# Routing chain in PSUM banks, one-hots in six operations, and another order of the second feed-forward

## The edit

Three things are changed together.

1. The arrays of `route_choose` and `route_slots` that are read together with another SBUF array lie in PSUM banks 0 to 2, so that an operation takes one input from SBUF; exp reads and writes a bank. Some small operations go or move (`cnt`, `gk`'s copy, `tmp16`, `end`).
2. The 64 one-hot instructions become six, each over 16 tiles with broadcast inputs; the table waits for two halves.
3. In the second feed-forward the shared parts run in the order 1, 3, 2 (`TURN`), the blocks follow, and group 0 comes after them. The last four tiles (group 3) are normalised into four slots, transposed during the gate-up of group 1, into `work` (`last_xT`). Exp stands before the down of group 1 on ScalarE, the counting between gate-up and down of group 3, the table after group 2. GpSimd gathers beside the adds of group 2. Results are loaded into 8 places instead of 13 and combined in the order of groups 1, 2, 3, 0; ScalarE's output stores come after group 0's shared part. In both feed-forwards pending router products are issued ahead of the down.

```diff
-        xn_slots = [xn[:, n, :] for n in range(2)] + [work[:, 2048 + n * D:2048 + (n + 1) * D] for n in range(5)]
+        xn_slots = [xn[:, n, :] for n in range(2)] + [work[:, 2048 + n * D:2048 + (n + 1) * D] for n in range(6)]
...
-        XN_AT = [j % len(xn_slots) if j < NT else j % 2 for j in range(GT * len(LN_ORDER))]
+        XN_AT = [j % 7 if j < NT else j % 2 for j in range(GT * (len(LN_ORDER) - 1))] + [0, 1, 6, 7]
...
+        last_xT = work[:, 2048:4096].bitcast(F16).rearrange("p (c v n) -> p c v n", c=KC, v=2)
+        def halves_of(kind, g):
+            return last_xT if (kind, g) == ("f1", G - 1) else xTp[:, XT_SLOT[kind, g], :, :, :]
+        XT_SLOT = {("f0", g): g % 3 for g in range(G)} | {("a", g): 2 for g in range(G)} | {("f1", g): g for g in range(G - 1)}
...
-        SH = lambda l, g: l * G + g
+        TURN = [[0, 1, 2, 3], [1, 3, 2, 0]]
+        SH = lambda l, g: l * G + TURN[l].index(g)
+        BEFORE = [G, G - 1]
+        TILES = [[GT * g + i for g in sorted(TURN[l][:BEFORE[l]]) + TURN[l][BEFORE[l]:] for i in range(GT)] for l in range(2)]
...
-        YIN_AT = [0, 1, 2, 3, 6, 7, 4, 5] + [0, 1, 6, 7] * 2 + [t % len(yin) for t in range(NT)]
+        YIN_AT = [0, 1, 2, 3, 6, 7, 4, 5] + [0, 1, 6, 7] * 2 + [2, 6, 7, 8, 9, 10, 11, 12] * 2
...
+                if m == 0:
                     for s in range(RING):
                         sp.wait_ge(put_s[s], ring_base(l + 1, s))
-                    sp.wait_ge(zadd_s, NT * (l + 1))
+                    sp.wait_ge(zadd_s, NT * l + GT * BEFORE[l])
...
+                early = u == l * G + BEFORE[l] - 1
...
-            for g in range(G):
+            for g in TURN[1][:BEFORE[1]]:
                 shared_part(1, g)
             experts(1)
+            for g in TURN[1][BEFORE[1]:]:
+                shared_part(1, g)
...
+            last_rows = [[("f1", 3, 0)], [("f1", 3, 1), ("f1", 3, 2)], [("f1", 3, 3)], []]
+            def shared_part(l, g, beside_gate_up=(), beside_down=(), beside=None, between=None):
...
-                    for tile in share(beside_gate_up, m):
+                    for tile in beside[m] if beside else share(beside_gate_up, m):
                         copy_T(*tile)
                     if m == 2:
                         high_part(0)
                     if m < 2 * SF - 1:
                         spread(m)
                 high_part(1)
+                if between:
+                    between(l)
...
+                    if n == NT:
+                        act.wait_ge(xn_out[7], 16 * stores_from(7, range(len(XN_AT))))
...
                 act.wait_ge(lb_s, l + 1)
-                nc.scalar.activation(work[:, 0:NT * E], work[:, 0:NT * E], ACT.Exp).then_inc(ex_s, 1)
+                nc.scalar.activation(bank[0][:, 0:NT * E], bank[0][:, 0:NT * E], ACT.Exp).then_inc(ex_s, 1)
...
-            shared_part(1, 0, (), [("f1", 3, i) for i in range(GT)])
-            router_exp(1)
-            for g in range(1, G):
+            shared_part(1, 1, beside=last_rows, between=router_exp)
+            for g in TURN[1][1:BEFORE[1]]:
                 shared_part(1, g)
             experts(1)
-            for t in range(NT):
-                act.wait_ge(comb_s, NT + t + 1)
+            for g in TURN[1][BEFORE[1]:]:
+                shared_part(1, g)
...
+                    for tile in beside[m] if beside else share(beside_gate_up, m):
                         fill(*tile)
+                flush()
                 if between:
...
-                        if l and g == 0 and n % 3 == 2:
+                        if u == G and n % 3 == 2:
                             pe.wait_ge(att_s, NT)
+                        if u == 2 * G - 1 and i == 0:
+                            pe.wait_ge(yo_s, 2 * NB)
...
-                    if n % 4 == 0:
-                        pe.wait_ge(onehot_s, l * TOPK * NT + n + 4)
+                    if n % NT == 0:
+                        pe.wait_ge(onehot_s, l * TOPK + n // NT + 1)
...
-                        pe.wait_ge(zc_s, NT * (l + 1))
+                        pe.wait_ge(zc_s, NT * l + GT * BEFORE[l])
...
-            shared_part(1, 0, (), [("f1", 3, i) for i in range(GT)])
-            shared_part(1, 1)
-            prefix(1)
+            shared_part(1, 1, beside=last_rows)
+            shared_part(1, 3, between=prefix)
             shared_part(1, 2)
-            shared_part(1, 3, between=table)
+            table(1)
             experts(1)
+            shared_part(1, 0)
...
+            def combine(l, m):
+                n, t = l * NT + m, TILES[l][m]
+                if n == NT + GT * BEFORE[1]:
+                    ve.wait_ge(zadd_s, 2 * NT)
...
+            R = [bank[n][:, h * NE:(h + 1) * NE] for n in range(2) for h in range(2)]
             def route_choose(l, pieces=()):
-                lg, tmp, sc, ms = A[0], A[1], A[2], A[3]
+                lg, tmp, sc, ms = R
+                first = A[1]
                 oh = [A[4], A[5]]
                 red = s16[:, 0:16]
-                gm, gk, gt_, g1 = (A[6][:, 64 * n:64 * n + 64].rearrange("p (t j) -> p t j", j=EG) for n in range(4))
+                gm, gt_, g2, gk = (R[0][:, 64 * n:64 * n + 64].rearrange("p (t j) -> p t j", j=EG) for n in range(4))
+                g1, away = (A[6][:, 64 * n:64 * n + 64].rearrange("p (t j) -> p t j", j=EG) for n in range(2))
...
-                settle(ve.tensor_copy(gk, g1))
                 settle(ve.scalar_tensor_tensor(out=gm, in0=g1, scalar=LOW, in1=gm, op0=ALU.mult, op1=ALU.add))
-                first_max(g1, gm, gt_, red, rev4, sh4)
-                settle(ve.tensor_tensor(gk, gk, g1, ALU.add))
-                settle(ve.tensor_scalar(gk, gk, -1.0, -LOW, ALU.add, ALU.mult))
+                first_max(g2, gm, gt_, red, rev4, sh4)
+                settle(ve.tensor_tensor(gk, g2, g1, ALU.add))
+                settle(ve.tensor_scalar(away, gk, -1.0, -LOW, ALU.add, ALU.mult))
                 s64 = [P, NT * EG, E // EG]
                 settle(ve.tensor_tensor(ms.rearrange("p (a b) -> p a b", b=E // EG), sc.rearrange("p (a b) -> p a b", b=E // EG),
-                                        gk.rearrange("p t j -> p (t j)").unsqueeze(2).to_broadcast(s64), ALU.add))
+                                        away.rearrange("p t j -> p (t j)").unsqueeze(2).to_broadcast(s64), ALU.add))
...
+                    gate = bank[2][:, 16 * k:16 * k + 16]
                     settle(ve.tensor_tensor(tmp, oh[k], sc, ALU.mult))
-                    settle(ve.tensor_reduce(red, te(tmp), AX.X, ALU.add))
+                    settle(ve.tensor_reduce(gate, te(tmp), AX.X, ALU.add))
                     if k == 0:
                         settle(ve.scalar_tensor_tensor(out=ms, in0=oh[0], scalar=LOW, in1=ms, op0=ALU.mult, op1=ALU.add))
-                    settle(ve.tensor_scalar(gates[:, k, :], red, 0.5 / (WS * WS), None, ALU.mult))
+                    settle(ve.tensor_scalar(gates[:, k, :], gate, 0.5 / (WS * WS), None, ALU.mult))
                 chosen = work[:, 4480:4608].bitcast(BF16)
+                if l:
+                    ve.wait_ge(xn_out[6], 16 * stores_from(6, range(len(XN_AT))))
...
+                nblk, start = s16[:, 16:32], s16[:, 32:48]
+                cmp = A[0].rearrange("p (a b) -> p a b", b=16)
+                below = bank[2][:, 256:512].rearrange("p (a b) -> p a b", b=16)
+                slot = te(R[1])
+                parts = bank[2][:, 64:64 + TOPK * NT]
                 sh = [P, E, 16]
-                settle(ve.tensor_tensor(below, kc(C_THR, 16).unsqueeze(2).to_broadcast(sh), kc(C_THR, 16).unsqueeze(1).to_broadcast(sh), ALU.is_gt))
+                settle(ve.tensor_tensor(cmp, kc(C_THR, 16).unsqueeze(2).to_broadcast(sh), kc(C_THR, 16).unsqueeze(1).to_broadcast(sh), ALU.is_gt))
+                settle(ve.tensor_scalar(below, cmp, float(P), None, ALU.mult))
...
-                settle(ve.tensor_tensor(cmp, cnt.unsqueeze(2).to_broadcast(sh), kc(C_THR, 16).unsqueeze(1).to_broadcast(sh), ALU.is_gt))
+                settle(ve.tensor_tensor(cmp, bank[1][:, 0:E].unsqueeze(2).to_broadcast(sh), kc(C_THR, 16).unsqueeze(1).to_broadcast(sh), ALU.is_gt))
...
-                ve.tensor_tensor(end, start, nblk, ALU.add)
-                settle(ve.tensor_scalar(tmp16, start, float(P), None, ALU.mult))
                 ve.wait_ge(prefix_s, l + 1)
-                settle(ve.tensor_tensor(slot, te(bank[0][:, 0:NE]), tmp16.unsqueeze(1).to_broadcast(S3), ALU.add))
+                settle(ve.tensor_tensor(slot, te(bank[0][:, 0:NE]), start.unsqueeze(1).to_broadcast(S3), ALU.add))
...
+                    settle(ve.tensor_reduce(parts[:, k * NT:(k + 1) * NT], te(A[2]), AX.X, ALU.add))
+                settle(ve.tensor_copy(slot_i[:, :], parts))
                 ve.tensor_scalar(r_i[:, :], slot_i[:, :], P - 1, None, ALU.bitwise_and)
                 settle(ve.tensor_scalar(b_i[:, :], slot_i[:, :], 7, None, ALU.logical_shift_right))
-                ve.tensor_copy(r_f, r_i[:, :])
-                settle(ve.tensor_copy(b_f, b_i[:, :]))
```

(31 more changed lines are left out.)

38 lines of the change are left out of this document (14 added, 24 removed).

## What the kernel has to compute

```
x = x + 0.5 * ffn(layernorm(x))
x = x + attention(layernorm(x))
x = x + 0.5 * ffn(layernorm(x))

ffn(t): scores = softmax(t @ router_w + router_b) + router_bias     # 16 experts in 4 groups
        keep the 2 groups with the largest maximum, then the 2 best experts in them
        y = sum over the 2 of  score * ((silu(t@w1+b1) * (t@w2+b2)) @ w3 + b3)   # hidden 128
        z = (silu(t@sw1+sb1) * (t@sw2+sb2)) @ sw3 + sb3             # shared expert, hidden 256
        return y + z
```

## The kernel as it stood

| | before |
|---|---|
| median of 3 runs | 704.87 us |
| profiled execution | 704.12 us |
| its span | 701.8 us |
| TensorE matmul busy | 555.3 us (79% of the span) |
| VectorE busy | 502.0 us (72%) |
| ScalarE busy | 229.9 us (33%) |
| GpSimd busy | 322.9 us (46%) |
| mean granted TensorE clock | 0.924 |

### Profiler output for the unedited kernel

How to read it: one execution, slowest core, us unless ns; L and a number is a source line. 1 busy time by engine, 2 the same in 40 slices (tenths; PEclk the granted TensorE clock), 3 DMA queues, 4 the chain that set the end, 5 groups by cost and what they waited for, 6 DMA issues and landing times.

```text
span 701.8 us, 11217 instructions
## 1 busy us (share of the span) xinstructions
PE 555.3 (79%) x3677; PEld 369.1 (53%) x3716; DVE 502.0 (72%) x1129; ACT 229.9 (33%) x457; POOL 322.9 (46%) x296
## 2 busy tenths in 40 slices
PE   2576877649999999629879999887989999999700
PEld 1243333227777777415466747443337777777400
DVE  3888899985767777479796546279935777677566
ACT  1345645242233322113324525352333322333100
POOL 0453344375777775304121230434558677776300
PEclk9899998869999999859989999999999999999955
DMA  8874600034444420073110101010015454521098
GB/s 325 312 285 162 267 1 1 0 122 148 163 153 150 171 105 17 19 282 123 57 61 1 61 1 60 16 46 1 0 31 163 150 177 143 181 91 33 2 368 348
DMA packets 35555, 84.16 MB, mean 120 GB/s; under 512 B 8618, under 2 KB 8746, under 8 KB 34352
## 3 DMA queue, kind: packets, MB, share of 16 engines
q0 software_dynamic: 15040, 33.60, 14.6%
q1 hardware_dynamic: 13408, 37.13, 14.4%
q10 hardware_dynamic: 7056, 12.74, 4.8%
HBM read 61.92 MB, written 37.22 MB: 141 GB/s over the span
## 4 chain that ended last, share of the span: by engine, by line
PE 58%; DVE 19%; DMA 7%; issue 5%; ACT 4%; POOL 4%; another core or an unknown queue 3%; SPq 0%; ACTq 0%; POOLq 0%; DVEq 0%
PE bank L622 16%; PE bank L852 6%; PE bank L848 6%; PE bank L849 6%; PE bank L829 6%; DVE w L955 2%; DVE st L964 2%; DMA work<-y_d 2%; PE bank L748 2%; DMA xT<-y_d 2%; PE bank L790 2%; PE bank L782 2%; DVE x L938 2%; PE bank L867 2%
## 5 line engine op out<-in xcount | busy, mean ns | idle before, releaser
L373 POOL DMA_INDIRECT y_d<-xT,sidx x94 | 95.0, 1011 | 59.0 <-DVE xT L1194 54.0
L367 POOL DMA_INDIRECT work<-xn_d,gidx x94 | 98.1, 1044 | 37.7 <-issue 26.1
L622 PE MATMUL bank<-xT,sw 128*128 128x512 f16 x384 | 92.8, 403 | 5.8 <-ACT shared L480 3.6
L849 PE MATMUL bank<-w,xT 128*128 x376 | 88.0, 274 | 0.0
L848 PE MATMUL bank<-w,xT 128*128 x376 | 88.0, 274 | 0.0
L551 ACT ACTIVATE xT<-bank 128x128 f32<-128x128 f32 x94 | 26.1, 278 | 169.0 <-PE bank L852 169.0
L1173 DVE TENSOR_TENSOR xT<-xT,bank 128x128 f32<-128x128 f32 x94 | 27.1, 288 | 75.3 <-ACT xT L551 75.3
L342 POOL TENSOR_TENSOR rstd<-veps,mhalf 128x4 f32<-128x4 f32 x12 | 13.4, 1120 | 145.9 <-DVE veps L973 145.9
L622 PE MATMUL bank<-w,work 128*128 x282 | 76.2, 379 | 1.6
L1185 DVE TENSOR_TENSOR xT<-bank,xT 128x512 f16<-128x512 f32 x94 | 63.9, 681 | 7.5 <-ACT xT L557 7.5
L622 PEld LDWEIGHTS bank<-xT,sw 128*128 128x128 f16 x384 | 38.7, 103 | 55.2 <-issue 11.7
(11 more groups left out here) (174 smaller groups left out, 1108.4 us busy)
## 6 DMA issues: line engine op xcount, KB each, us to landing
w<-w_in SPq DMA_DIRECT2D x7, 1024.0 KB, 6.8
xT<-y_d SPq DMA_DIRECT2D x14, 512.0 KB, 8.9
xn_d<-xn ACTq DMA_DIRECT2D x22, 256.0 KB, 2.0
shared<-y_d SPq DMA_DIRECT2D x10, 512.0 KB, 4.7
x<-x_in SPq DMA_DIRECT2D x4, 1024.0 KB, 12.7
work<-y_d SPq DMA_DIRECT2D x8, 512.0 KB, 10.5
out<-x ACTq DMA_DIRECT2D x16, 256.0 KB, 5.5
w<-w_in SPq DMA_DIRECT2D x1, 3584.0 KB, 11.5
```

The lines of the kernel that those rows point to most:

```text
L367: pool.indirect_dma_start(xg[:, s, :], None, xn_d[l][:, :], bass.IndirectOffsetOnAxis(ap=gidx[:, b:b + 1], axis=0), bounds_check=last_toke ...
L373: pool.indirect_dma_start(y_d[l][:, :], bass.IndirectOffsetOnAxis(ap=sidx[:, b:b + 1], axis=0), yo[:, s, :], None, bounds_check=last_resul ...
L622: ins = pe.matmul(o, lhs(l_part), rhs(r_part), start=start and l_part + r_part == 0, stop=stop and l_part == 1)
L849: pe.matmul(o, xgT[:, r, c, 0, :], weights(c, 1), start=False, stop=False)
```

## Timing with the edit

Faster: a run takes 4.1% less time than it did.

The kernel with the change takes 675.54 us (median of 4 runs, 674.91 to 676.23) against 704.57 us for the kernel before (4 runs, 702.88 to 705.49). The ratio is 0.9591, with a 95% interval of 0.957 to 0.9612: 28.8 us less, give or take 1.5. The profiled span falls from 701.8 to 672.6 us, so 29.2 us are to be found in the two traces.

A forecast was written before the change was run, and what follows sets the result against it. Routing ahead of the blocks was taken as bound by VectorE's work in the first feed-forward and PE's order in the second; -11.5 - 17.6 + 0 (tail) = -29.1 us gave 675.8, stated as 676, range 667 to 688.

The forecast's parts named there:

- the tail: After the last expert block: no change in length, with -2 and +4 us as ends.
- the one-hots: First feed-forward: the one-hot instructions fall from 15.6 to 8.1 + 3 = 11.1 us, gaining 4.5.
- Chain and splits: First feed-forward, 71 to 107: fewer VectorE stalls beside GpSimd and a dropped copy gain 4.3 us.
- the slots: First feed-forward, 107 to 124: two small operations gone and about 2 us of stalls, gaining 3.3.
- stalls only change hands: Rival, first feed-forward: weight splits take every stall, so the gain is 6 instead of 11.5, total 681.5; chance 0.20.
- the 0.5 for a low clock: Second feed-forward: 0.5 us charged because PE's clock may be low at first after idling before the blocks.
- keeps its shape: Second feed-forward: the stretch from first gather to first gate-up stays at 7.04 us.
- The cover of the one-hots: Second feed-forward: slot arithmetic and one-hots stay hidden, done at about 490, ten us before the table asks.
- the bound of 0.06 either way: Routing chain, second feed-forward: VectorE writing a bank costs -0.06 to +0.06 us per operation, over some 32 operations.
- the rival built on a dear bank: Rival: writing a bank costs 0.06 us more per operation, 1.9 in the second feed-forward, about 2.5 in the first: 680.5; chance 0.12.
- The chain still held up: Rival: GpSimd still stalls the routing chain; 5.6 us return in the second feed-forward, about 4 in the first: 685.5; chance 0.06.
- the clock that stays low: Rival: PE's clock stays low in the second run of blocks, each taking up to twice 2.83 us: 705 and up; chance 0.04.

The follow-up runs named there:

- the numbers in a bank: The changed kernel with the row and block numbers that the one-hot comparisons read placed as f32 in a PSUM bank: 672.67 us.
- cutting the adds: The changed kernel with GpSimd's four adds of group 0's shared part behind the blocks cut to one column of 512: 675.23 us.
- the chain in SBUF: The changed kernel with the routing chain's arrays moved from PSUM banks back to SBUF, all else as changed: 685.93 us.

## Looking back

### Why the prediction was right or wrong

The predicted time, 676.0, is 0.5 us from the measured one, and the parts were expected where they are. That it is so close is luck: 2.3 us too much in the first feed-forward cancel against 1.6 too little in the second and 0.7 in the tail.

*First feed-forward, 9.2 us gained where the working had 11.5.* The term that was most mis-sized is the one-hots: "8.1 us, plus 3 for GpSimd", so 11.1; they took 13.2. (The working's own lengths, 2.3 and twice 0.95 for each half, add up to 8.4 and not 8.1; and the row it took 1.04 ns an element from gives 952 / 768 = 1.24, while the step from 256 elements in 426 ns to 768 in 952 gives 1.03, by which 2.3 is right.) GpSimd lengthened five of the six by 0.95 to 1.1 us, 5 us in all. With the numbers in a bank they take 8.4 us, and the first gate-up comes at 147.14 and 146.18 in the two kernels that have them there, where 146.5 was predicted. Counted from the chain's start, as that start moves from execution to execution, the stage takes 75.15 and 74.92 us in these two and 77.06 to 78.71 in the four without. That GpSimd is the cause of the long one-hots, and that they cost 2 to 3 us, is thereby shown. Chain and splits gave 3.0 instead of 4.3 (from 71.70 to 103.81), the second term that was mis-sized; the slots gave 3.8 instead of 3.3, the chain started 0.5 later, and from the last one-hot to the gate-up 0.6 was gained. The rival that stalls only change hands was partly true: eight splits are long now where two were (1.31 at 81.80, for one), in place of seven operations of the chain, but the stage gained more than the rival's 6. What the working did not see is the next limit, PE's gate-up of group 3, which ends 2.86 us before the last one-hot: one-hots shorter by more than that would not have moved the table, PE's part being as it was.

*Second feed-forward, 19.2 us where the working had 17.6.* The early steps came out to a tenth: logits at +15.55 (+15.5 predicted), the sum over the exp at +19.77, "chosen" at +33.7 (+33.9), PE's wait gone but for 0.22 us. The excess is small pieces behind it: counting took 1.4 us instead of 1.9 before the down began, group 3's down 6.1 instead of 6.9, and the 0.5 for a low clock was not needed. From the first gather to the gate-up, on the other hand, it took 7.79 us instead of 7.04, because that gather took 1.90 (the term "keeps its shape" missed by 0.75; the last section has the cause). The first block does run at the lower clock after PE's idle of 5.78 us, as the granted clock of three stretches shows (length, PE busy, clock, DMA share, GB/s):

```profile
496.00:499.40 3.40, 2.14 (x8) 0.50 0.38 93
499.40:502.00 2.60, 2.60 (x16) 0.58 0.40 112
502.00:510.00 8.00, 7.95 (x66) 1.00 0.59 168
```

It is 0.50 (1.2 GHz) from the first gathered rows up to the first gate-up and back at 1.00 from 502. That gate-up does take longer, 2.47 us to the transposes behind it against 1.65 before; yet the block's down starts 7.16 us after it, against 7.29 before, where PE waited 0.34 and 0.26 us for gathered rows in between. So the low clock cost nothing on balance there. The cover of the one-hots was 4.8 us (they end at 484.5, the table starts at 489.29), not ten: they took 13.2 us again for 11.1, and the table came 1.5 us sooner than worked out.

*The banks.* The operations that write a bank take 0.43 us at 128x256 (450.69), those from a bank into SBUF 0.42 (457.35), as those within SBUF do; the bound of 0.06 either way was not used up. The Trainium skill's figure in "VectorE: DVE Perf Modes", section on the TRN2 errata, by which an operation from PSUM would be an estimated 65 ns longer, is not borne out by these rows, and the rival built on a dear bank goes with it.

*The tail*, predicted unchanged, is 0.7 us shorter. The reason given (room beside transfers) is what cutting the adds showed; VectorE was nearer to the limit than the working of 692.5 to 699.5 made it look, since it now works without a gap, but the transfers end as late with shorter combines.

*The chain still held up, and the clock that stays low:* the first is refuted by the chain's operations of 0.42 to 0.43 us beside GpSimd and by the chain in SBUF (11 us), the second by the blocks' unchanged 134 us.

### What to carry to other kernels

Where VectorE runs beside GpSimd, look for operations of one shape in two lengths, and see whether the long ones start inside a GpSimd operation; moving one input of a dependent chain to PSUM took the stall away here at no cost per operation. It pays only until something else ends last; VectorE's idle time behind the chain then shows what was not paid out (5.13 us with the one-hot numbers in a bank). An operation that fuses many small ones is not immune: with two SBUF inputs five of six met GpSimd here, so put its small operand in a bank too. Count lengthened operations on the path only after asking what ends last if they go: 3.8 us of them in the tail were worth 0.3, within what the runs can tell from nothing, while the one-hots' stalls were worth about the 2.86 us that PE waited.

### What the runs showed of the hardware

Over the routing stretches of all ten traces, 128x256 f32 operations on two tensors fall into two clean groups. With at least one input from a bank they take 0.41 to 0.43 us, whether they start well inside a GpSimd operation on tensors (92 of them) or not; with both inputs in SBUF they take 0.41 to 0.48, but 0.75 to 1.49 where they start well inside one (all 18).

A stall of VectorE lasts until the GpSimd operation under way has ended: the split at 77.76 ends 0.55 us after GpSimd's product, and the others cost 0.6 to 1.1 us beside GpSimd operations of 1.2 to 1.3. It works both ways: GpSimd's adds take 1.27 us alone, and four of them beside the slot arithmetic and the one-hots took 7.25 (1.81 each), four beside the one-hots of the chain in SBUF 9.48. Not only two SBUF inputs are held: the integer operation at 114.68, with one, took 1.25 instead of 0.17, while reductions of 128x256 from SBUF took 0.41 to 0.43 us, 30 of them started inside a GpSimd operation. The Trainium skill, "SBUF — State Buffer", section "Who interferes with whom", says that whichever of VectorE and GpSimd comes first holds a shared pair of ports for its whole instruction, that a VectorE instruction with two SBUF inputs, or a copy, cast or tensor_scalar in a two-port mode, contends for it, and that a reduction never does on trn2; the numbers above agree in all three.

The first gather of the second run took 1.90 us in the change and 1.11 in other kernels. GpSimd's idle time before it is not the reason, as two kernels have 1.11 or 1.12 after the same 6.06 us. VectorE's operation on two SBUF arrays beside it is; the change, then the kernel with short adds in the tail:

```profile
491.57 0.96 DVE L1202 TENSOR_TENSOR work<-keep,s 128x768 f32<-128x768 f32 x1
491.62 1.90 POOL L376 DMA_INDIRECT work<-xn_d,gidx  x1 [6.06 <-DVE gidx L1194]
...
493.03 1.03 DVE L1203 TENSOR_TENSOR work<-keep,s 128x768 f32<-128x768 f32 x1
493.07 1.11 POOL L377 DMA_INDIRECT work<-xn_d,gidx  x1 [6.06 <-DVE gidx L1195]
```

In the change the gather ends 0.99 us after VectorE's operation, which kept its 0.96; it waited for it. In the other kernel VectorE's operation is the one that is held, by 0.07 us, so the gather came first. The same holds for every first gather of the ten traces: those of 1.77 to 2.03 us begin inside that operation and end 0.99 to 1.15 us after it; those of 1.11 to 1.28 begin when no operation of VectorE on two SBUF arrays holds them up. Which of the two comes first, when they start within 0.05 us of each other, varied between kernels with the same code up to there, and it moves the first gate-up by 0.6 to 0.8 us. A kernel that keeps that operation off the gather was not run.
